# TensorE's side items between the two score products of an attention slot

## The edit

The call that places a side item moves from the end of the slot to the place between the two score products. Nothing else is altered; the other engines' programs are the same.

```diff
             for slot in range(-LEAD, ALL):
                 if slot >= 0:
                     scores(slot)
+                if slot in MISC:
+                    misc(*MISC[slot])
                 if slot + LEAD < ALL:
                     max_scores(slot + LEAD)
                 if slot >= 2:
                     pv(slot // 2 - 1, slot % 2)
-                if slot in MISC:
-                    misc(*MISC[slot])
             for half in range(2):
                 pv(ALL // 2 - 1, half)
             misc(*MISC[ALL + 4])
```

## What the kernel has to compute

```python
q, k, v = proj(wq, bq), proj(wk, bk), proj(wv, bv)      # x @ w.T + b, 16 heads of 16
q = q * cos + rotate_half(q) * sin
k = k * cos + rotate_half(k) * sin
scores = jnp.einsum('bhqd,bhkd->bhqk', q, k) / np.sqrt(HD)
attn = jax.nn.softmax(scores, axis=-1)
out = jnp.einsum('bhqk,bhkd->bhqd', attn, v)
...
x = _layernorm(x + out @ wo.T + bo)
x = _layernorm(x + experts(x))
```

## Where the time went without the edit

| what | value |
|---|---|
| median of three runs | 2500.63 us (2499.86 to 2501.21) |
| profiled execution, its time | 2498.58 us |
| its span in the trace | 2496.8 us |
| TensorE matmul busy | 2316.9 us, 93% |
| VectorE busy | 2052.5 us, 82% |
| ScalarE busy | 1720.9 us, 69% |
| 960 to 1140 us: TensorE, VectorE, ScalarE busy | 179.77, 159.35, 136.68 us |
| the same stretch: granted TensorE clock | 1.00 of full speed |

### Its profile

How to read it: one execution, slowest core, us unless ns; L and a number is a source line. 1 busy time by engine, 2 the same in 40 slices (tenths; PEclk the granted TensorE clock), 3 DMA queues, 4 the chain that set the end, 5 groups by cost and what they waited for, 6 DMA issues and landing times.

```text
span 2496.8 us, 51679 instructions
## 1 busy us (share of the span) xinstructions
PE 2316.9 (93%) x19216; PEld 1386.2 (56%) x19216; DVE 2052.5 (82%) x3101; ACT 1720.9 (69%) x2423; POOL 527.2 (21%) x490
## 2 busy tenths in 40 slices
PE   5999999999999999999999998652999999999992
PEld 2333333333333333333333333542999999999992
DVE  5788888888889889889889990772898899988995
ACT  0177777777777777777777777223878888788871
POOL 1021021021021020120120004573222222222222
PEclk6599999999999999999999999665999999999996
DMA  8022022032031031130130200246445554555325
GB/s 252 1 73 65 2 76 62 1 84 54 1 90 48 6 103 31 30 95 14 40 98 2 69 1 6 86 141 200 122 121 140 171 128 122 138 132 164 60 49 150
DMA packets 123896, 201.36 MB, mean 81 GB/s; under 512 B 20064, under 2 KB 79840, under 8 KB 117600
## 3 DMA queue, kind: packets, MB, share of 16 engines
q1 hardware_dynamic: 100064, 167.35, 22.8%
q0 software_dynamic: 21888, 28.72, 6.1%
q10 hardware_dynamic: 1792, 3.15, 0.5%
HBM read 191.33 MB, written 74.42 MB: 106 GB/s over the span
## 4 chain that ended last, share of the span: by engine, by line
PE 88%; POOL 3%; DVE 3%; issue 2%; ACT 2%; DMA 2%; SPq 0%; POOLq 0%; ACTq 0%; DVEq 0%
PE bank L650 23%; PE wide L630 17%; PE bank L780 14%; PE wide L799 14%; PE wide L615 13%; POOL slots L563 3%; PE bank L678 3%; PE bank L687 2%; PE wide L765 1%; ACT probs L869 1%; PE bank L669 1%; DVE mpart L976 1%; DMA probs<-probs 1%; DVE stat L1239 0%; DVE v_all L1227 0%
## 5 line engine op out<-in xcount | busy, mean ns | idle before, releaser
L976 DVE TENSOR_REDUCE mpart<-wide 128x2 f32<-128x1024 f32 x1024 | 1246.9, 1225 | 189.7 <-PE wide L615 175.9
L869 ACT ACTIVATE probs<-wide 128x1024 f32<-128x1024 f32 x1024 | 1048.2, 1024 | 341.7 <-PE wide L630 337.5
L650 PE MATMUL bank<-probs,vw 128*20 128x256 f32 x8192 | 644.4, 386 | 4.7 <-ACT part L860 0.6
L630 PE MATMUL wide<-kq 50*128 50x512 f32 x2048 | 513.3, 498 | 0.8 <-DVE mpart L976 0.8
L615 PE MATMUL wide<-kq 48*128 48x512 f32 x2048 | 469.8, 456 | 23.3 <-DMA kq<-halves 19.4
L630 PEld LDWEIGHTS wide<-kq 50*128 50x128 f32 x2048 | 191.0, 183 | 408.2 <-issue 272.8
L799 PE MATMUL wide<-x_r,w_r 128*128 128x256 f32 x2880 | 401.8, 286 | 6.6 <-DVE w_r L1131 5.1
L780 PE MATMUL bank<-w_r,h_r 128*128 128x256 f32 x2880 | 384.3, 283 | 1.1 <-DVE free L1179 1.1
L799 PEld LDWEIGHTS wide<-x_r,w_r 128*128 128x128 f32 x2880 | 369.1, 193 | 7.3 <-issue 5.2
L780 PEld LDWEIGHTS bank<-w_r,h_r 128*128 128x128 f32 x2880 | 362.6, 192 | 1.3 <-DVE free L1179 1.3
L929 ACT ACTIVATE free<-wide,bup_sb 128x256 f32<-128x256 f32 x480 | 246.6, 514 | 131.6 <-PE wide L799 129.6
(11 more groups left out here) (143 smaller groups left out, 1314.6 us busy)
## 6 DMA issues: line engine op xcount, KB each, us to landing
v_all<-w_exp SPq DMA_DIRECT2D x120, 1024.0 KB
halves<-hl SPq DMA_DIRECT2D x64, 512.0 KB, 3.8
kq<-halves SPq DMA_DIRECT2D x112, 192.0 KB, 4.1
free<-slots SPq DMA_DIRECT2D x60, 264.0 KB, 3.2
bdn_sb<-b_exp SPq DMA_DIRECT2D x60, 128.0 KB, 2.1
swapped<-plain SPq DMA_DIRECT2D x56, 128.0 KB, 2.3
v_all<-x_t SPq DMA_DIRECT2D x8, 512.0 KB, 9.0
v_all<-x SPq DMA_DIRECT2D x4, 1024.0 KB, 10.3
```

Source lines behind the costliest of these rows:

```text
L630: last = nc.tensor.matmul(dst[:, e * QC:(e + 1) * QC], kq[rows, g % 2, 1, kt // NQ, pr, kt % NQ * P:(kt % NQ + 1) * P], kq[rows, g % 2, 0, ...
L650: last = nc.tensor.matmul(banks[6][32 * h:32 * h + VW, cols], vw[:, g % 2, kt, h, :], probs[:, step % 2, h, cols], start=(kt == 0 and half ...
L869: nc.scalar.activation(probs[:, step % 2, 2 * pr:2 * pr + 2, :], wide[PLACE["P2", slot] % 3][:, :].rearrange("p (e c) -> p e c", e=2), ACT ...
L976: nc.vector.tensor_reduce(mpart[:, bn % 2, :, pr, t, kc], wide[PLACE["P1", n] % 3][:, :].rearrange("p (e c) -> p e c", e=2), X, ALU.max).t ...
```

## Forecast, written ahead of the run

TensorE was taken to set the pace, busy 179.8 of 180 us; 39 us of split pairs less about 7 us of waits and 4 us of stores gave about 28 us slower, 2528 us, range 2496 to 2541.

## Timing with the edit

New time over old: 1.0144, so slower.

The changed kernel takes 2531.33 us, the median of four runs (2525.64 to 2548.72). The kernel before, run beside it, takes 2500.24 us (2495.82 to 2501.21). The ratio is 1.0144, with a 95% interval of 1.011 to 1.0178: slower, by 31 us in the medians.

What follows compares the result with a forecast made beforehand.

Steps and rivals of the forecast that it cites:

- The first step: On TensorE in the attention loop: score pairs overlap only as neighbours; split by an item, 0.86 us in place of 0.67.
- The size of that cost: On TensorE, 0.19 us more in each of 207 slots whose side item splits the score pairs, 39 us in all.
- The waits given back: In the loop, items fill waits on ScalarE's exponential, about 7 us back; earlier copies of finished projections, about 4 us.
- The items ahead of slot 0: Ahead of slot 0, the 32 value items keep the same cyclic order and cost nothing.
- The rival that VectorE starves: In the loop, the item delays the second score pair and so VectorE, the second busiest engine; no chance given.

## Afterwards

### Why the prediction was right, and where its terms were off

**The main cause.** TensorE sets the pace of the attention loop (179.96 of 180 us busy, at full clock), and a full-height side item between the two score pairs, or the value product there, ends their overlap. As neighbours the pairs start 0.34 us apart and the value product follows 0.33 us later; split, each takes 0.43 us. A slot with a projection item grew from 1.87 to 2.05 us. With the value product put between the pairs, and the items left at the slot's end, the kernel took 2535.65 us against 2502.46 before; with the items moved inside the slot but the pairs left together, 2497.66. So it is the split that costs, not the items' place.

**What the layout has to do with it.** The score pairs are made of half-height products, over 48 or 50 rows in each half of TensorE's height. With projection and value items over 64 rows in place of 128, which leaves half of each product out, the kernel took 2466.18 us with the items between the pairs and 2465.74 behind the value product; the slot took 1.66 us in both. A count fits these times: such a slot changes between half height, full height and the value product's four columns of 32 four times in the changed kernel (2.05 us), three times in the kernel before (1.86), and twice with half-height items (1.66): 0.2 us for each change. The Trainium skill, page "TensorEngine Tiling (Array Packing)", section "Key Properties", says that changing the tiling mode, and not just the tile, drains TensorE; the 0.2 us steps agree with it. The count does not fit every kind of slot: the product of a row of maxima is 32 columns wide as the value product is, so between the pairs it adds two changes, and its typical (median) slot grew by 0.31 us, not by 0.4. These runs also do not tell two causes apart: the drain itself, and the overlap that a full-height product can't have because it needs both halves. The half-height item does away with both at once, so which of them makes the 0.2 us is not shown.

**The first step, that the pairs overlap only as neighbours, held for the change, but was too wide.** The forecast read this from one row of the kernel before, in which the second pair had waited for an exponential and then took 0.43 us until the value product. In the changed kernel both pairs take 0.43 us (0.42 to 0.44) in the slots with an item. But with a half-height item between them, the item starts 0.34 us after the first pair, as a second pair would, and the place costs nothing: what stands between matters, and not only that something does.

**The size of that cost was taken as 0.19 us for every item, and this step was off for two kinds of four.** Projection and value items came out near it (0.18 and 0.17 us in the means). The rows of maxima cost 0.26 us (1.320 to 1.581). Behind the value product such an item was nearly free: its start came 0.45 us after the value product's, and the next pair 0.15 us after it, 0.60 us in place of the 0.56 without an item. That cheap place is lost too. The transposes cost 0.15 us (1.857 to 2.004). In sum the errors nearly cancel: the four kinds cost 37.6 us in the means against 39 forecast, in 204 slots in place of 207, as three of the items counted lie in slots with only one pair.

**The waits given back were put at 11 us and were less.** The item was to fill the time in which the second pair waits for ScalarE's exponential, and to let ScalarE store a finished projection ahead of the next exponential. The forecast set 39 us of cost against 11 us of saved waits, 28 us net. The loop grew by 34.5 us. If the growth of the typical (median) slot is taken as the cost, 0.194 us for 144 projection and value items, 0.31 for 30 maxima and 0.16 for 30 transposes, the cost is 42 us and the return, as what is left, some 8 us; this division is an estimate. The store did come sooner: in the kernel before, the exponential behind a finished projection started 0.69 us after its score pair (703.80 to 704.49), because ScalarE was storing the projection (from 703.90, 0.69 us); in the same place of the changed kernel it started 0.55 us after (727.05 to 727.60), the store of 726.47 having ended at 727.15.

**That the total came so close was in part luck.** In the loop both errors point the same way, 34.5 us in place of 28. The parts of the kernel outside the loop, at which the forecast did not look, took 2.7 us off that in the profiled executions. The medians differ by 31 us.

**The items ahead of slot 0 cost nothing, as forecast.** There a slot takes 1.87 us in both kernels, at a granted clock of 0.50, TensorE's lower level.

**The rival that VectorE starves falls.** Its idle time ahead of the reductions rose from 189.7 to 224.3 us, about as much as the loop lost. With each reduction cut from 1225 to 693 ns, which leaves half of the scores out of the maxima, the changed kernel took 2531.17 us, the same as with the full reduction, and VectorE idled 753.9 us there.

### What to carry to other kernels

When TensorE sets the pace, count its changes of layout (half height, full height, columns of 32) along the program order and keep products of one layout together: here, with projection and value items, each change that was added or taken away went with about 0.2 us, a tenth of such a slot. An engine that waits more after a change need not be starved by the new order; see first whether TensorE's own starts have moved apart, and cut the waiting engine's work to test it. A wait that happens to split two products in the trace of before can show what splitting them will cost, as it did here.

### What the runs showed that was not expected

Half-height items made the kernel 1.4 to 1.6% faster (ratios 0.9845 and 0.9862), at the same number of matmuls and columns; 10 to 27 us were expected and some 36 came. Two parts show in the trace with the items behind the value product: the loop is 17.9 us shorter (1432.8 to 1414.9), within what was expected, and the lead-in 12.4 us (first L630 at 97.54 in place of 109.99), where value items alternate with score pairs at the lower clock and had not been counted.

Taking 43% off VectorE's largest group moved the changed kernel by nothing that can be measured, although that engine is 81% busy.
